# Coupling network: first layer from two float32r parts of x and of the weights

**Profiler page.** One profiled execution on the slowest core, in us unless ns is written; L12 is line 12 of the kernel. 1 busy time (PEld: TensorE's weight loads), 2 busy tenths in 40 slices (PEclk: granted clock), 3 DMA queues, 4 the chain that ended last, 5 costly groups with the idle time before them and its releaser, 6 DMA issues. The chain is left out here.

```text
span 5105.2 us, 103667 instructions
## 1 busy us (share of the span) xinstructions
PE 4890.6 (96%) x42852; PEld 2041.1 (40%) x42852; DVE 4444.0 (87%) x5078; ACT 3781.3 (74%) x7207; POOL 375.3 (7%) x546
## 2 busy tenths in 40 slices
PE   8799999999999899779999999999999999999998
PEld 5333333333333466434443333333333333333443
DVE  7799988988876599479999999999999999998346
ACT  3377887887887433338888888888888888888853
POOL 4100000000000233300000000000000000000120
PEclk9699999999999899979999999999999999999999
DMA  6301010010000000430001010000100000000000
GB/s 192 92 11 38 8 41 8 14 41 8 14 8 2 15 14 9 160 88 6 6 11 41 8 34 12 5 8 8 35 11 7 5 8 5 8 4 2 9 1 33
DMA packets 140172, 131.52 MB, mean 26 GB/s; under 512 B 62389, under 2 KB 99573, under 8 KB 139701
## 3 DMA queue, kind: packets, MB, share of 16 engines
q1 hardware_dynamic: 130724, 119.03, 7.8%
q10 hardware_dynamic: 8976, 5.86, 0.7%
HBM read 76.75 MB, written 46.66 MB: 24 GB/s over the span
## 5 line engine op out<-in xcount | busy, mean ns | idle before, releaser
L1529 DVE TENSOR_REDUCE att_mx<-ps 128x2 f32<-128x1024 f32 (+2 forms) x3200 | 3724.3, 1192 | 267.1 <-PE ps L1367 169.8
L1506 ACT ACTIVATE att_probs<-ps 128x512 f32<-128x512 f32 (+3 forms) x6400 | 3378.4, 583 | 623.8 <-PE ps L1430 273.6
L1470 PE MATMUL ps<-att_probs,att_V 128*17 128x256 f32 (+1 forms) x22016 | 1722.1, 387 | 0.3 <-ACT att_outT L1522 0.2
L1430 PE MATMUL ps<-att_Q,K 50*128 50x512 f32 (+3 forms) x5632 | 1457.9, 490 | 23.1 <-ACT att_probs L1506 22.1
L1367 PE MATMUL ps<-K,att_Q 48*128 48x512 f32 (+3 forms) x6400 | 1363.5, 407 | 74.8 <-DVE att_mx L1529 41.5
L1430 PEld LDWEIGHTS ps<-att_Q,K 50*128 50x128 f32 x5632 | 566.8, 184 | 1191.3 <-ACT att_probs L1506 1100.7
L1470 PEld LDWEIGHTS ps<-att_probs,att_V 128*17 128x17 f32 x22016 | 373.6, 96 | 918.6 <-issue 510.6
L1367 PEld LDWEIGHTS ps<-K,att_Q 48*128 48x128 f32 x6400 | 645.3, 190 | 151.9 <-DVE att_mx L1529 107.0
L1461 PE MATMUL ps<-att_probs,att_V 128*17 128x256 f32 x3072 | 238.9, 387 | 0.1
L1425 PE MATMUL ps<-att_Q,K 50*128 50x256 f32 x1536 | 206.5, 330 | 1.3 <-ACT att_probs L1506 1.3
L1866 POOL MEMSET mix_power<- 128x1 f32 x1 | 0.1, 98 | 2642.6 <-POOLq L132 2642.6
(11 more groups left out here) (216 smaller groups left out, 2589.1 us busy)
## 6 DMA issues: line engine op xcount, KB each, us to landing
att_Q<-qhi_scratch SPq DMA_DIRECT2D x232, 64.0 KB, 2.3
K<-khi_scratch SPq DMA_DIRECT2D x212, 64.0 KB, 2.3
v_scratch<-proj_vpad SPq DMA_DIRECT2D x16, 544.0 KB, 4.1
att_Q<-qlo_scratch SPq DMA_DIRECT2D x116, 64.0 KB, 2.3
att_V<-v_scratch SPq DMA_DIRECT2D x53, 136.0 KB, 2.4
K<-klo_scratch SPq DMA_DIRECT2D x106, 64.0 KB, 2.3
att_Q<-att_negT SPq DMA_DIRECT2D x280, 4.0 KB
proj_x<-in_L_attn_x SPq DMA_DIRECT2D x8, 512.0 KB, 6.5
```

The costliest lines, as they stand in the source:

```text
L1430: mm = pe.matmul(ring(at)[:, lo:QB], K[rows, par_of(u), j, kt * P:(kt + 1) * P], Q[rows, slot_of(u), j, lo:QB], start=True, stop=True)
L1470: mm = pe.matmul(ps[VW * h:VW * h + HV, 6, lo:(part + 1) * (QB // 2)], V[:, par_of(v), kt, HV * h:HV * (h + 1)], probs[:, (n_key[v] + kt) ...
L1506: act.activation(probs[:, (n_key[u] + kt) % PBUFS, h if half_wide(u) else column(h), lo:QB], ring(at)[:, lo:QB], ACT.Exp, scale=SCALE).the ...
L1529: dve.tensor_reduce(mx[:, u % 2, :, j, qt, c], ps[:, 2 + 2 * pair:4 + 2 * pair, 0:max_width(u, i) // 2], AX.X, ALU.max).then_inc(max_taken, 1)
```

**Old kernel.**

- median of 3 runs: 5102.71 us (5096.27 to 5104.26)
- the profiled execution: 5106.96 us, span 5105.2 us
- PE busy (share of the span): 4890.6 us (96%)
- DVE busy: 4444.0 us (87%)
- ACT busy: 3781.3 us (74%)
- granted TensorE clock, mean: 0.967

**Task.**

```python
x = layernorm(x + attention_0(x)); x = layernorm(x + ffn_0(x)); x = layernorm(x + attention_1(x))
gf = global_net(x.mean(axis=1))                       # one number
out = x
for _ in range(3):
    h = gelu(out @ w1 + b1)                           # 256 -> 256
    h = gelu(h @ w2 + b2)                             # 256 -> 128
    h = gelu(h @ w3 + b3)                             # 128 -> 64
    tf = sigmoid(h @ w4 + b4)                         # 64 -> 1
    coupling = 0.1 + adaptive_range * (0.7 * gf + 0.3 * tf - 0.5) * 2.0
    out = out + coupling * twist(out)                 # twist: quarters swapped, some negated
x = layernorm(x + out)
```

**Change tried.** The first layer of all tasks but the first two is computed from two float32r parts. ScalarE copies x of a task (128 x 1024 elements) and once the weights into float32r (`split_x`); VectorE subtracts this part from the whole and leaves the remainder, also float32r (`leave_x`), two tasks ahead. TensorE multiplies high by high, low weights by high x, and high weights by low x: three float32r matmuls in the place of one float32 matmul. The parts lie in `K`, a tile that the attention no longer needs. Tasks 0 and 1 keep the float32 matmuls. For tasks from 2 on TensorE waits for the remainder of x.

```diff
@@ coupling
+        WHOLE = 2
+        spare = FLOCK * QB
+        w1_parts = [x_parts[:, a, :, spare:spare + D] for a in range(2)]
+
+        def room_of(k):
+            return slice(k % FLOCK * QB, (k % FLOCK + 1) * QB)
...
@@ VectorE
+                def leave_x(k):
+                    dve.wait_ge(s["x_hi"], k - WHOLE + 1)
+                    dve.tensor_tensor(x_parts[:, 1, :, room_of(k)], xT_all[:, :, cols_of(k)],
+                                      x_parts[:, 0, :, room_of(k)].bitcast(F32), ALU.subtract).then_inc(s["x_lo"], 1)
...
+                dve.wait_ge(s["w_hi"], 1)
+                dve.tensor_tensor(w1_parts[1], nets.w1[:], w1_parts[0].bitcast(F32), ALU.subtract).then_inc(s["w_lo"], 1)
+                leave_x(WHOLE)
                 for slot in range(1, TASKS + 2):
                     if slot <= TASKS:
                         update(slot - 1)
+                    if slot + 2 < TASKS:
+                        leave_x(slot + 2)
                     for p in finished(slot):
                         settle(p)
@@ TensorE
                 def first(k, m):
-                    if m == 0 and k >= FLOCK and cycle_of(k) > 0:
-                        pe.wait_ge(s["x_new"], k - FLOCK + 1)
+                    if m == 0 and k >= WHOLE:
+                        pe.wait_ge(s["x_lo"], k - WHOLE + 1)
+                        if k == WHOLE:
+                            pe.wait_ge(s["w_lo"], 1)
...
                     for c in range(DC):
-                        mm = pe.matmul(bank1(k, m), nets.w1[:, c, m * P:(m + 1) * P], xT_all[:, c, cols_of(k)],
-                                       start=(c == 0), stop=(c == DC - 1))
+                        if k < WHOLE:
+                            mm = pe.matmul(bank1(k, m), nets.w1[:, c, m * P:(m + 1) * P], xT_all[:, c, cols_of(k)],
+                                           start=(c == 0), stop=(c == DC - 1))
+                            continue
+                        for a, b in ((0, 0), (1, 0), (0, 1)):
+                            mm = pe.matmul(bank1(k, m), w1_parts[a][:, c, m * P:(m + 1) * P], x_parts[:, b, c, room_of(k)],
+                                           start=(c == 0 and (a, b) == (0, 0)), stop=(c == DC - 1 and b == 1))
                     mm.then_inc(s["made1"], 1)
@@ ScalarE
+                def split_x(k):
+                    if cycle_of(k) > 0:
+                        act.wait_ge(s["x_new"], k - FLOCK + 1)
+                    elif k >= FLOCK:
+                        act.wait_ge(s["made1"], 2 * (k - FLOCK) + 2)
+                    act.activation(x_parts[:, 0, :, room_of(k)], xT_all[:, :, cols_of(k)], ACT.Copy).then_inc(s["x_hi"], 1)
+
+                act.activation(w1_parts[0], nets.w1[:], ACT.Copy).then_inc(s["w_hi"], 1)
+                split_x(WHOLE)
...
                     if slot >= 1:
                         tan(slot - 1)
+                        if slot + 2 < TASKS:
+                            split_x(slot + 2)
```

More of the change, by code:

```diff
@@ L1940, in net_loads, with coupling @@
             (n.cols[:, 2:3], w["range"].partition_broadcast(P))]
-def coupling(nc, core, ps, ident, nets, xT_all, sums, x_all, out):
+def coupling(nc, core, ps, ident, nets, xT_all, x_parts, sums, x_all, out):
     CYCLES = 3
@@ L1979, in coupling @@
         var, rstd, power = sb("var", [P, 2, 2]), sb("rstd", [P, 2, 2]), sb("power", [P, 2])
-        names = ("set net_steps g_prod g_act made1 made2 made3 made4 hid1 hid2 hid3 tanned coef twisted x_new "
+        WHOLE = 2
[3 more added lines that the diff above has]
+            return slice(k % FLOCK * QB, (k % FLOCK + 1) * QB)
+        names = ("w_hi w_lo x_hi x_lo set net_steps g_prod g_act made1 made2 made3 made4 hid1 hid2 hid3 tanned coef twisted x_new "
                  "turned ln_steps root normed")
@@ L2259, in build @@
         core.clear()
-        coupling(nc, core, ps, ident, nets, xT_all, sums, a_all, out)
+        coupling(nc, core, ps, ident, nets, xT_all, K, sums, a_all, out)
 _OUT = (1, T, D)
```

**Predicted.** TensorE was taken to bound the coupling, VectorE the first flock's settling slots. About 14 to 15 slots keeping 0.86 us gave 12 us, less 1 and less 1, so about 10 us gained: 5092.5 us, range 5084 to 5102.

**Outcome.** About level: a run takes 0.21% less time than it did.

The changed kernel takes 5087.88 us (median of 14 runs, 5080.98 to 5102.51) against 5099.34 us before (14 runs, 5088.54 to 5117.35). The ratio is 0.9979, with a 95% interval of 0.9970 to 0.9989: faster by 0.21%, or 10.7 us, with 5.6 to 15.3 us inside the interval. (The two medians themselves lie 11.5 us apart.)

What follows compares the result with a forecast made beforehand.

Steps and rivals of the forecast that it cites:

- TensorE sets the pace, and the extra copy and subtraction are off the path in quiet slots: In the coupling: TensorE busy 40.00 of 40 us, VectorE 15.68 where no block settles, ScalarE 17.90, leaving room for added work.
- A float32r product takes one pass, 0.215 us, so a slot gains 0.86 us: First layer of a task: twelve float32r matmuls take 2.58 us where four float32 matmuls take 3.44.
- VectorE sets the pace in the first flock's four settling slots (10 to 13): Settling slots: VectorE 9.7 us with the subtraction against TensorE's 7.6; these and slots just behind gain nothing, perhaps lose 1.
- The last two settling slots with a first layer (22 and 23) hardly gain: Late settling slots: they run at VectorE's 8.3 us, so they save almost nothing.
- The strongest way to a slower kernel, a float32r product of 0.33 us: First layer: twelve products take 4.0 us, each slot grows 0.5, kernel about 5116 us; slower by over 0.2% given 0.08.
- the number of slots that keep it: Over the 22 tasks with float32r products: about 14 to 15 slots keep their 0.86 us, 12 us in all.
- 1 us for VectorE's stalls: First flock's settling slots and those just behind: perhaps 1 us lost, taken off the 12 us.
- 1 for a slower product: First layer: 1 us taken off the 12 us for a float32r matmul maybe a little slower than one pass.

**Why the prediction was right, and which terms were off.**

The main cause of the gain: three float32r products of 512 columns take 0.70 us where one float32 matmul took 0.86, and TensorE sets the pace. A slot is TensorE's work for one task. In a quiet slot no block is finished; in a settling slot VectorE also adds the residual of a finished block and normalizes it, and TensorE turns its tiles. The change makes a quiet slot 0.66 us shorter (7.60 to 6.94 us), and 19 of the 22 slots with float32r products gain that much, 12.5 us in all. 3.8 us are given back: 2.5 in slots 12 to 14, where TensorE waits for VectorE and then runs at the lower clock; 0.8 in slot 0, where the clock rises later; 0.5 at the end. The coupling (from its first large matmul to the end of the span) is 8.7 us shorter in the profiles. The whole kernel is 10.7 us faster by its runs, with an interval of 5.6 to 15.3 that holds the 8.7.

Forecast were 5092.5 us and a gain of about 10 us; measured were 5087.88 us and 10.7. The forecast started from a median of 3 runs, 5102.71 us; the 14 runs of the kernel before have their median at 5099.34.

- **TensorE sets the pace, and the extra copy and subtraction are off the path in quiet slots: right.** With copies and subtractions put in but the float32 matmuls kept, quiet slots took 7.60 us, as before, and the part of the kernel behind slot 0 grew by 0.8 us. With the float32r products kept, but only four tasks' parts made and used over again, quiet slots took 6.95 us and the coupling 199.8 against 212.3.
- **A float32r product takes one pass, 0.215 us, so a slot gains 0.86 us: mis-sized.** The products follow each other every 0.2325 us. Twelve of them cost 0.21 us more than assumed, and a slot gains 0.66 us. The forecast took off 1 us in all for this; over 19 slots it is 3.8 (16.3 us at 0.86 a slot, 12.5 measured). Weight loads of half the width (0.14 us instead of 0.19) shortened the slot by only 0.07 us.
- **VectorE sets the pace in the first flock's four settling slots (10 to 13): right in kind, too wide in place.** VectorE needed 9.33 us per settling slot (from 4970.98 to 4980.31 and on to 4989.64 us), near the 9.7 forecast; the subtraction took 1.22 us and not 1.38. But its slack carried the first two settling slots, which gained in full. Only the last two and the slot behind them were longer than before, by 0.55, 1.09 and 0.84 us. The forecast had the four slots and those just behind them gain nothing, or lose 1 us; slots 10 to 14 together lost 1.2. With the same work, but the parts of tasks 12 to 14 made in slots 4 to 6, where VectorE has room, slots 12 to 14 took 7.79, 7.79 and 6.86 us instead of 8.98, 9.52 and 8.33, and the coupling without slot 0 fell by 4.2 us, from 196.2 to 192.1. That shows both that the stall comes from VectorE's load there and what it costs.
- **The last two settling slots with a first layer (22 and 23) hardly gain: wrong.** They gained 0.65 us each, since no subtraction is left in them and VectorE starts them with slack. Part of it came back at the end: from there to the last store the kernel takes 26.40 us instead of 25.89. VectorE is busy for 21.49 of these 26.40 us and TensorE for 7.46. With the float32 matmuls kept and the parts made, this end took 25.93 us, and with the float32r products and hardly any parts made 26.29; so it goes with the shorter slots and not with the subtractions.
- **What was not in the sum: the clock.** Behind the turn that waited 1.36 us TensorE ran at 1.2 GHz for a while, and the second layer took 3.37 us instead of 1.88. TensorE had no wait in slot 14, so this is where its 8.33 us came from, against 6.86 at the upper clock. Slot 0 ran longer at the lower level too and took 7.34 us instead of 6.56.
- **The strongest way to a slower kernel, a float32r product of 0.33 us, did not happen:** 0.2325 was measured.

So the total came out close partly by luck, because two errors went against each other: the saving per slot was put too high (0.86 where 0.66 was measured), and the number of slots that keep it too low (14 to 15, where 19 kept it). Slots times saving come to 12 to 13 us either way. The forecast took off 1 us for VectorE's stalls and 1 for a slower product; the stalls, the clock and the end gave back 3.8.

**What to carry to other kernels.**

Three float32r products in the place of one float32 matmul save less than the count of passes says, here 0.16 of 0.86 us instead of a quarter, and only where TensorE sets the pace. The work that makes the parts should be put where its engine has slack: here three subtractions in the wrong slots cost 4.2 us, and none in slots where VectorE had room. Where a change acts on one stage, measure this stage in the trace: the six profiles differ by up to 33 us in when the coupling begins (4873.49 to 4906.49 us), while its quiet slots repeat to some hundredths.

**What the hardware showed that was not expected.**

**A short wait and the clock.** After the wait of 1.36 us the granted clock stood at 0.50 from 4988.40 to 4991.10 us. In the kernel that loads only half of the weight columns for its float32r products, a wait of 1.18 us was followed by a second layer of 3.18 us, also at 0.50. After a wait of 1.01 us (changed kernel) and one of 0.61 us (float32 matmuls kept, parts still made) the second layer kept its 1.88 us. What decides between them these runs do not show.

**The start of the coupling.** TensorE has been mostly idle there: it waits 3.44 us for VectorE before its first small matmul. In the changed kernel the clock rises at about 4889.0 us, 6.1 us behind the start of this matmul (4882.95):

```profile
4888.00:4889.00 1.00, 1.00 (x2) 0.48 (x3) 0.00 (x0) 0.45 (x2) 0.00 (x0) 0.50 0.00 0
4889.00:4890.00 1.00, 1.00 (x4) 0.32 (x2) 0.00 (x0) 0.00 (x0) 0.00 (x0) 0.98 0.00 0
```

In the kernel before it rises 4.3 us behind it (4892.00 to about 4896.3):

```profile
4895.00:4896.00 1.00, 1.00 (x2) 0.06 (x1) 0.00 (x0) 0.00 (x0) 0.00 (x0) 0.50 0.00 0
4896.00:4897.00 1.00, 1.00 (x4) 0.49 (x4) 0.00 (x0) 0.42 (x1) 0.00 (x0) 0.84 0.00 0
```

(Columns: us, then busy time of PE, PEld, DVE, ACT and POOL, granted clock, DMA share, GB/s.) The four further kernels, all built from the changed one, rise after 6.2 to 7.1 us. Slot 0 took 6.56 us before, and 7.34, 7.82, 7.78, 7.83 and 7.40 us in the changed kernel and these four; the later the rise, the longer the slot. All five are later than the one profile of the kernel before. Whether the change has a hand in this, or only the moment at which the coupling begins, can't be said from one profile of the kernel before. The Trainium skill, "TensorE: Matmul & The Clock Gate", section "What's actually happening", says that the point of the rise varies from run to run by about 0.5 us either way, because the hardware's look at activity doesn't restart with the kernel. The spread here (4.3 to 7.1 us) is wider than that, and no run shows what it comes from.
